# Two self-attentions of a two-layer transformer kernel written anew as one pipeline over steps of four heads

## The chip, the cores and the metric

The kernel runs on one core of one Trainium2 chip. The metric is the device time of one execution in microseconds; the kernel before was timed three times. The profile is of one more execution, taken by the hardware profiler. Engine names are those of the profile: PE is TensorE's matmul and PEld its weight load, DVE is VectorE, ACT is ScalarE, POOL is GpSimd, SP is SyncE, which here issues the DMAs.

## The reference

Two transformer layers on x of 16 batches, 256 tokens, 128 channels, with a context of 1601 rows. What matters here are the two self-attentions, one in each layer; each has 16 heads, and both are causal in different ways (cut to the core):

```python
# layer 0: head size 8 (C = 128)
att = einsum('bhqd,bhkd->bhqk', q, k) * scale
att = where(tril, att, -inf)                 # mask ahead of the softmax
y = einsum('bhqk,bhkd->bhqd', softmax(att), v)
# layer 1: head size 32 (16 heads, 512 columns of q, k and v)
a = softmax(einsum('bhsd,bhtd->bhst', q, k) * D ** -0.5)
a = a * (t > s)                              # mask behind the softmax, sums over all keys
o = einsum('bhst,bhtd->bhsd', a, v) @ li1_w + li1_b
```

All other parts (two cross-attentions, the norms, three feed-forwards, a quantized feed-forward) are the same in both kernels.

## The kernel before, in words

The stages run one after the other, each in a block of its own: norms n0, self-attention a0 (head size 8), cross-attention c0, feed-forward f0, context norms, norms n1, self-attention a1 (head size 32), f1, norms n2, cross-attention c1, f2, and the quantized f3. `layers` (L3473) calls them. The profile leaves the number in a name out, so a0 and a1 both show as `a_...` and the two are told apart by line: a0 is `attention_in_bf16_parts` (L1020 to L1858), a1 is `attention` (L180 to L1018). The cross-attentions show as `c_...`.

In both self-attentions the 16 batches are the outer loop (two batches to a turn of a hardware loop, eight turns), and a batch has four steps of four heads, 64 steps in all. Scores are made transposed, keys on the partitions, in two key tiles (kt) of 128 keys by four heads by 256 queries. So that exponentials don't overflow, the row maxima of the scores are subtracted first: they are found from a second, untransposed score product, turned to a row by TensorE, and written as two more rows of the stacked queries QS.

One step, in the order of TensorE's queue:

- `score` (a0 L1588/L1591, a1 L755): the scores of this step's two key tiles into psS; ScalarE's exponential (L1436, L612) turns each tile into E.
- `score_maxima` (L1549/L1552, L723) of the **next** step, into the ring of PSUM slots psA, two heads to a job; VectorE reduces each job (L1775, L934) and makes the bf16 parts of the maxima.
- `maxima_rows` (L1564, L736) of the next step, behind those parts; VectorE places them in QS (L1790, L950). Only then can the next step's `score` begin, so finding the maxima, placing them, scoring and exponentials stand in one row.
- `weigh` (L1615, L770/L777): E times the values into psO; ScalarE copies psO to Y (L1448, L624). In a1 GpSimd first multiplies the diagonal block of E by a mask (L518, four calls a key tile), and TensorE makes the sums of the exponentials over both key tiles in psD (`add_rows`, L786).

Once a batch, in its first step, the next batch's queries and keys are projected (L682/L684), cut in parts, written to DRAM scratch and read back in stacked form (`stack`, L421 and L438) by SP. At a batch's last step the next values are projected (L695) and copied, and the batch is finished on the spot: VectorE inverts the sums (L963, L1803), spreads them (stream shuffles), multiplies Y, TensorE makes the output product (L809, L1644), VectorE adds the residue. TensorE's queue goes on with the next batch's first `score` only behind that output product:

```python
if g == NG - 1:
    if not final:
        values_out(values())
    output(b)
```

## Time and profile before

| what | us |
|---|---|
| three runs: median (lowest to highest) | 6612.25 (6598.54 to 6613.89) |
| the profiled execution: its own time | 6612.28 |
| its span from the first to the last instruction | 6610.6 |
| stage a0, from its first instruction to the next stage's | 50.5 to 749 |
| stage a1 | 2879 to 3783 |
| stage c0 (its steps) | 849 to some 2400 |
| stage c1 (its steps) | some 4060 to 6110 |

Over the whole span PE is busy 78%, DVE 61%, ACT 40%, POOL 28%; these are means over stages with different limits, and a matmul's end is modelled, so a busy PE is not PE at its peak. The granted clock of a stretch is TensorE's, 1.00 for 2.4 GHz and 0.50 for 1.2 GHz. In a timeline the columns are start, length, engine, line, operation, output and inputs, count, and in brackets the idle time of the engine just before with what ended it.

### The profile page before, as it was taken

How to read it: one execution, taken by the hardware profiler on the slowest of the kernel's cores; microseconds unless marked ns; L12 is line 12 of the kernel's file. 1: busy time of each engine (PE TensorE's matmuls, PEld its weight loads, DVE VectorE, ACT ScalarE, POOL GpSimd, SP SyncE). 2: the span in 40 equal slices, each digit the busy share in tenths (PEclk: the TensorE clock that was granted, in tenths of full speed). 3: DMA queues.
4: the chain of work that ended last, by engine and by line, in shares of the span. 5: the costliest groups of instructions: out<-in, count | busy, mean ns of one | idle time of the engine just before them, and what ended most of it. 6: DMA issues, size and time to landing. Idle time of an engine off the chain costs nothing. (4 is left out here: it accounts for less than half of the span.)

```text
span 6610.6 us, 118940 instructions
## 1 busy us (share of the span) xinstructions
PE 5132.5 (78%) x40849; PEld 3256.4 (49%) x40849; DVE 4050.2 (61%) x8634; ACT 2639.5 (40%) x3382; POOL 1841.4 (28%) x1602
## 2 busy tenths in 40 slices
PE   4777499999999976227677656999999999998541
PEld 3555355555555545125455434555655555655311
DVE  4555478778778753645444445666666666665448
ACT  1222145555555541212222222555555555554320
POOL 1000000000000012212222213666666666666100
PEclk9777689999999987557788676999999999999765
DMA  1111112212212200334444203443444334432000
GB/s 36 29 29 29 43 40 56 64 43 54 64 44 52 61 4 5 75 70 96 95 95 96 67 1 87 103 105 98 102 102 104 99 101 105 102 101 66 6 0 13
DMA packets 330669, 420.03 MB, mean 64 GB/s; under 512 B 95432, under 2 KB 213072, under 8 KB 328144
## 3 DMA queue, kind: packets, MB, share of 16 engines
q1 hardware_dynamic: 328912, 407.29, 25.7%
q10 hardware_dynamic: 1280, 6.56, 0.4%
q8 instruction: 278, 4.55, 0.3%
q14 instruction: 199, 1.63, 0.1%
HBM read 160.55 MB, written 95.70 MB: 39 GB/s over the span
## 5 line engine op out<-in xcount | busy, mean ns | idle before, releaser
L2682 DVE TENSOR_REDUCE c_maxima<-c_psA 128x1 f32<-128x512 f32 (+1 forms) x3328 | 2075.3, 664 | 724.1 <-PE c_psA L2456 675.6
L2321 ACT ACTIVATE YT<-c_psS 128x1024 f32<-128x1024 f32 (+1 forms) x1664 | 1633.5, 1021 | 1301.1 <-PE c_psS L2482 642.4
L2456 PE MATMUL c_psA<-c_KS,c_QS 96*128 96x512 f32 (+1 forms) x4096 | 1253.5, 394 | 118.4 <-DVE c_KP L2659 51.3
L2237 POOL TENSOR_TENSOR c_sums<-c_sums,YT 128x1024 f32<-128x1024 f32 x448 | 1063.0, 2373 | 93.4 <-POOL c_sums L2237 76.3
L2456 PEld LDWEIGHTS c_psA<-c_KS,c_QS 96*128 96x128 f32 x4096 | 663.2, 192 | 545.8 <-issue 263.4
L2499 PE MATMUL c_psO<-YT,XO 128*32 128x256 f32 (+1 forms) x9984 | 771.2, 389 | 2.2 <-ACT YT L2321 1.8
L2486 PE MATMUL c_psS<-c_QS,c_KS 98*128 98x256 f32 (+1 forms) x3328 | 505.9, 290 | 7.9 <-issue 7.1
L2482 PE MATMUL c_psS<-c_QS,c_KS 98*128 98x512 f32 (+1 forms) x1664 | 496.4, 411 | 6.8 <-issue 6.5
L2486 PEld LDWEIGHTS c_psS<-c_QS,c_KS 98*128 98x128 f32 (+1 forms) x3328 | 443.6, 186 | 85.6 <-issue 42.4
L2499 PEld LDWEIGHTS c_psO<-YT,XO 128*32 128x32 f32 (+1 forms) x9984 | 234.5, 108 | 352.1 <-issue 240.5
L518 POOL TENSOR_TENSOR a_EM<-a_E,later 128x128 f32<-128x128 f32 x512 | 215.0, 455 | 555.7 <-ACT a_E L612 555.7
L2482 PEld LDWEIGHTS c_psS<-c_QS,c_KS 98*128 98x128 f32 (+1 forms) x1664 | 288.9, 186 | 117.9 <-issue 41.6
L934 DVE TENSOR_REDUCE a_maxima<-a_psA 128x2 f32<-128x512 f32 x256 | 172.0, 688 | 232.4 <-PE a_psA L723 232.0
L2659 DVE TENSOR_TENSOR c_KP<-c_psA,c_KP 128x512 fp32r<-128x512 f32 (+1 forms) x256 | 135.3, 571 | 208.2 <-ACT c_KP L2286 208.2
L1436 ACT ACTIVATE a_E<-a_psS 128x1024 f32<-128x1024 f32 (+1 forms) x128 | 103.6, 810 | 373.5 <-PE a_psS L1591 373.5
L2499 PE MATMUL c_psO<-YT,A 128*32 128x256 f32 (+1 forms) x3328 | 245.2, 392 | 0.0
L2430 PE MATMUL c_psA<-c_kv,c_wk 64*128 64x256 f32 (+1 forms) x1120 | 187.2, 399 | 54.5 <-DMA c_kv<-context_normed 26.4
L2217 POOL TENSOR_TENSOR c_den<-c_den,c_Y 128x256 f32<-128x256 f32 x32 | 23.5, 735 | 700.7 <-ACT c_Y L2360 700.7
L2445 PEld LDWEIGHTS c_psA<-c_wv,c_kv 64*128 64x128 f32 (+1 forms) x2080 | 160.3, 186 | 91.0 <-issue 91.0
L612 ACT ACTIVATE a_E<-a_psS 128x1024 f32<-128x1024 f32 x128 | 128.5, 1022 | 182.8 <-PE a_psS L755 182.6
L2445 PE MATMUL c_psA<-c_wv,c_kv 64*128 64x128 f32 (+1 forms) x2080 | 186.7, 287 | 18.8 <-DVE c_maxima L2682 3.3
L2919 PE MATMUL n_psT<-ident,n_z 128*128 128x128 f32 x96 | 23.6, 428 | 216.5 <-DVE n_z L2835 216.5
(303 smaller groups left out, 7121.0 us busy)
## 6 DMA issues: line engine op xcount, KB each, us to landing
c_KS<-c_KP SPq DMA_DIRECT2D x1536, 64.0 KB, 2.0
c_KS<-c_KP SPq DMA_DIRECT2D x768, 72.1 KB, 2.1
c_KS<-c_k_parts SPq DMA_DIRECT2D x48, 800.5 KB, 10.8
c_k_parts<-c_KP SPq DMA_DIRECT2D x16, 1601.0 KB, 5.6
a_KS<-a_k_parts SPq DMA_DIRECT2D x48, 512.0 KB, 7.2
a_QS<-a_q_parts SPq DMA_DIRECT2D x48, 512.0 KB, 13.5
c_QS<-c_q_parts SPq DMA_DIRECT2D x192, 128.0 KB, 2.6
c_q_parts<-c_QP SPq DMA_DIRECT2D x80, 256.0 KB, 2.0
```

The lines of the kernel that those rows point to most:

```text
L518: ins = nc.gpsimd.tensor_tensor(EM[:, kt, hh, :], E[:, (g * KT + kt) % ER, hh, kt * P:kt * P + P], r.later[:, :], ALU.mult)
L934: nc.vector.tensor_reduce(dst, src, AX.X, ALU.max).then_inc(free[slot], 1)
L2237: nc.gpsimd.tensor_tensor(sums[:, :, :], before, E[:, (k * KT + q) % ER, :, :], ALU.add).then_inc(added, 1)
L2321: nc.scalar.activation(E[0:n, (k * KT + kt) % ER, :, :], psS[0:n, (k * KT + kt) % SR, :, :], ACT.Exp, scale=scale).then_inc(exped, 1)
L2430: ins = mm(psA[:, slot, piece:piece + n], wk[rows, group * P:group * P + P], kv[rows, kv_slot, at:at + n], start=True, stop=True)
L2445: ins = mm(psA[0:n, slot, j * P:j * P + P], kv[rows, kv_slot, at:at + n], wv[rows, group * P:group * P + P], start=True, stop=True)
L2456: ins = mm(psA[:, slot, j * n:j * n + n], QS[0:MAX_AT, slot_q, g if small else 0, hh, qt * P:qt * P + P], KS[0:MAX_AT, slot_k, g if small ...
L2482: ins = mm(out[:, h0:h0 + 2, :], KS[0:MAX_AT + 2, slot_k, k % NG, a:a + n], QS[0:MAX_AT + 2, slot_q, k % NG, h0:h0 + 2, :], start=True, st ...
L2486: ins = mm(out[:, hh, :], KS[0:MAX_AT + 2, slot_k, hh, a:a + n], QS[0:MAX_AT + 2, slot_q, 0, hh, :], start=True, stop=True)
L2499: ins = mm(psO[32 * hh:32 * hh + 32, 0, :], v, E[0:n, (k * KT + kt) % ER, hh, :], start=kt == 0, stop=kt == KT - 1, skip_group_check=True)
L2659: return nc.vector.tensor_tensor(dst, src, of.bitcast(F32), ALU.subtract)
L2682: nc.vector.tensor_reduce(maxima[:, qt, heads[0]:heads[0] + len(heads), c], src, AX.X, ALU.max).then_inc(free[job[0]], 1)
```

## The change

One function, `self_attention`, takes the place of `attention` and `attention_in_bf16_parts`. What it does:

- The maxima are made one step earlier: during step s TensorE makes the maxima products of step s+2 and turns the maxima of step s+1, and `score(s+1)` closes the step. The ring psA has three slots in both stages (before: two in a1).
- VectorE places the maxima of two heads and ScalarE of the other two (before: VectorE all four). VectorE's reductions give the negative maxima at once; a0 has three maxima jobs a step (before four), a1 four.
- The work of once a batch is spread over the batch's four steps: queries, keys, values, output product, one to a step. The output and the normalisation of batch b-1 run in the steps of batch b; values, Y and the stacked buffers are double. GpSimd sums the denominators and normalises Y (before: VectorE); VectorE still inverts and spreads. Queries and keys are projected two batches ahead.
- Four batches to a turn, the first batch's steps written out ahead of a loop of three turns, the last turn behind it.
- a0: stacked parts in F32R (three products) in place of bf16 (six products); the heads of a group share one stack of keys, and the stacked queries hold zeros for the other heads, so two heads are scored by one product of 512 columns; the biases of q and k are added by ScalarE and VectorE while they take the products out, the value and output biases are folded into one row that is added to X once.
- a1: the mask is one GpSimd call a key tile (128x512, with the mask copied for four heads); GpSimd adds the two tiles of exponentials (`add_tiles`, 128x1024), and TensorE makes the sums from that one tile, in the second half of psO, behind the weighing. One ScalarE copy takes both halves of psO. E lies in r.XO, and the result goes to r.QT in place of r.XO; f1 reads it there.

On TensorE, a step of a1 before (one without projections; psD holds the sums, psO the weighed values), from the maxima products to the end:

```order
L723 MATMUL a_psA<-a_KS,a_QS 128x256 x2
L793 REGISTER_ALU
L786 MATMUL a_psD<-a_E,group_hot 32x256 x4
L777 MATMUL a_psO<-a_EM,a_V 32x128 x4
L723 MATMUL a_psA<-a_KS,a_QS 128x256 x2
L729 REGISTER_ALU
L666 REGISTER_ALU
L736 MATMUL a_psA<-identb,a_max_parts 2x128 x8
L793 REGISTER_ALU
L786 MATMUL a_psD<-a_E,group_hot 32x256 x4
L770 MATMUL a_psO<-a_E,a_V 32x128 x4
L777 MATMUL a_psO<-a_EM,a_V 32x128 x4
```

and a step of a1 in the change (L685 the maxima products, L646 a projection, L731 the sums, L706 the next step's scores):

```order
L668 MATMUL a_psA<-identb,a_max_parts 2x128 x8
L685 MATMUL a_psA<-a_KS,a_QS 128x256 x2
L638 REGISTER_ALU
L685 MATMUL a_psA<-a_KS,a_QS 128x256 x6
L638 REGISTER_ALU
L646 MATMUL a_psA<-a_xk,a_wk 128x256 x4
L738 ISA
L740 MATMUL a_psO<-XO,a_V 32x128 x4
L745 MATMUL a_psO<-a_EM,a_V 32x128 x8
L731 MATMUL a_psO<-XO,group_hot 32x256 x4
L694 REGISTER_ALU
L706 MATMUL a_psS<-a_QS,a_KS 128x256 x8
```

The row of the maxima (L668) stands ahead of the maxima products (L685) and not behind them, the two groups of sums became one, and the next scores come last. On GpSimd, a step of a1 before (L518 the mask):

```order
L516 ISA
L518 TENSOR_TENSOR a_EM<-a_E,later 128x128 x4
L516 REGISTER_ALU
L518 TENSOR_TENSOR a_EM<-a_E,later 128x128 x4
```

and in the change, the last step of a batch (L432 the masks, L439 the addition, L461 the denominators):

```order
L432 TENSOR_TENSOR a_EM<-XO,a_later_heads 128x512
L50 REGISTER_ALU
L432 TENSOR_TENSOR a_EM<-XO,a_later_heads 128x512
L50 REGISTER_ALU
L439 TENSOR_TENSOR XO<-XO 128x1024
L423 ISA
L423 COPY a_xq<-QT 128x256
L425 REGISTER_ALU
L425 COPY a_xk<-YT 128x256
L50 ISA
L461 TENSOR_TENSOR a_den<-a_den,a_Y 128x256
```

Eight masking calls became two, and an addition of 128x1024 stands behind them, ahead of everything that the next step's masks wait behind.

The core of the diff, a1's part of the new functions (lines that only rename are left out):

```diff
+                def mask(at, kt):
+                    wait_apart(pool, r, exped, SR + KT * at.s + kt + 1)
+                    if kt == 0:
+                        wait_apart(pool, r, pv, at.s + 2)
+                    nc.gpsimd.tensor_tensor(EM[:, kt, :, :], E[:, (at.k * KT + kt) % ER, :, kt * P:kt * P + P],
+                                            later[:, :, :], ALU.mult).then_inc(masked, 1)
+                def add_tiles(at):
+                    first, second = (E[:, (at.k * KT + kt) % ER, :, :] for kt in range(KT))
+                    wait_apart(pool, r, masked, KT * (at.s + 1))
+                    nc.gpsimd.tensor_tensor(first, first, second, ALU.add).then_inc(added, 1)
...
+                    if not small:
+                        for kt in range(KT):
+                            mask(at, kt)
+                        add_tiles(at)
+                    if at.after_batch and at.g in (1, 2):
+                        normalize(at.b - 1, 1 - at.par, 2 * (at.g - 1))
...
+                    if at.source:
+                        source(at.b + 3, 1 - at.par)
+                    sum_group(at)
...
+            def _(act):
+                def exps(s, k):
+                    act.wait_ge(pv, s + 1)
+                    for kt in range(KT):
+                        act.wait_ge(scored, KT * s + kt + 1)
+                        nc.scalar.activation(E[:, (k * KT + kt) % ER, :, c0:T], psS[:, kt, :, c0:T],
+                                             ACT.Exp, scale=scale).then_inc(exped, 1)
+                def step(t, k, last):
+                    if at.next_step:
+                        ring.take()
+                        place_maxima(at.ahead(1), ring.take())
...
+                    act.wait_ge(pv, at.s + 3)
...
+                        nc.scalar.activation(Y[:, at.par, at.g:at.g + 2, :], psO[:, :, :], ACT.Copy).then_inc(y_out, 1)
+                    if at.next_step:
+                        exps(at.s + 1, k + 1)
...
+            def _(pe):
+                def sum_tiles(at):
+                    pe.wait_ge(added, at.s + 1)
+                    for hh in range(HG):
+                        ins = mm(psO[32 * hh:32 * hh + 32, 1, :], r.hot[:, at.g, :], E[:, (at.k * KT) % ER, hh, :],
+                                 start=False, stop=True, skip_group_check=True)
+                    ins.then_inc(pv, 1)
+                def step(t, k, last, value_jobs):
+                    if at.next_step:
+                        rows = maxima_rows(at.s + 1)
+                    if at.after_next:
+                        g, slot, fills = at.ahead(2)
+                        if g == 0:
+                            wait_apart(pe, r, stacked[slot], 16 * STACK_DMAS * (fills + 1))
+                    if small:
+                        weigh_upto_own(at, 0)
+                        score_maxima(at.ahead(2), some)
+                        weigh_upto_own(at, 1)
+                    else:
+                        score_maxima(at.ahead(2), some)
+                    if at.queries:
+                        project(wq, xq, at.par)
+                    if at.keys:
+                        project(wk, xk, at.par)
+                    if at.values:
+                        value_jobs = values(1 - at.par)
+                    if at.out:
+                        output(at.b - 1, 1 - at.par)
+                    if not small:
+                        weigh_later(at)
+                        sum_tiles(at)
+                    if at.next_step:
+                        for job in rows:
+                            pe.wait_ge(free[job[0]], emptied(job))
+                        score(at.s + 1, at.ahead(1))
...
-        attention_in_bf16_parts(nc, r, "a0", own, D=8, cross=False, mask="before", kv_src=r.QT, resid=r.X, dest=r.X)
+        self_attention(nc, r, "a0", own, D=8, kv_src=r.QT, resid=r.X, dest=r.X)
-                attention(nc, r, "a1", own, D=32, cross=False, mask="after", kv_src=r.YT, resid=r.A, dest=r.XO)
+                self_attention(nc, r, "a1", own, D=32, kv_src=r.YT, resid=r.A, dest=attended)
```

## Rows read from the trace of the kernel before

**Rows 1.** The page's first line.
```profile
span 6610.6 us, 118940 instructions
```
**Rows 2.** Windows: length, busy us (instructions) of each engine, clock, DMA share; a0, a1.
```profile
50.50:749.00 698.50, 497.44 (x4160) 354.02 (x4160) 371.86 (x860) 149.22 (x256) 48.91 (x96) 0.76 0.15 28
2879.00:3783.00 904.00, 618.26 (x4736) 436.82 (x4736) 423.96 (x833) 218.21 (x295) 228.28 (x544) 0.76 0.42 94
```
**Rows 3.** Instructions of line L1436 (a0): min/median/max ns, first and last start.
```profile
L1436 ACT ACTIVATE a_E<-a_psS x128: 592/810/1024, 95.0 to 735.2; 128x1024 f32<-128x1024 f32 x64, 128x512 f32<-128x512 f32 x64
```
**Rows 4.** Instructions of line L612 (a1), as above.
```profile
L612 ACT ACTIVATE a_E<-a_psS x128: 1017/1023/1026, 2938.6 to 3766.6; 128x1024 f32<-128x1024 f32 x128
```
**Rows 5.** Timeline of ACT in a0, two ordinary steps and a batch boundary.
```profile
317.65 0.38 ACT L1448 ACTIVATE a_Y<-a_psO 128x256 f32<-128x256 f32 x1 [1.41 <-PE a_psO L1615]
...
323.27 0.38 ACT L1448 ACTIVATE a_Y<-a_psO 128x256 f32<-128x256 f32 x1 [1.41 <-PE a_psO L1615]
...
330.30 0.38 ACT L1448 ACTIVATE a_Y<-a_psO 128x256 f32<-128x256 f32 x1 [1.18 <-PE a_psO L1615]
...
344.50 1.02 ACT L1436 ACTIVATE a_E<-a_psS 128x1024 f32<-128x1024 f32 x1 [12.26 <-PE a_psS L1591]
```
**Rows 6.** Timeline of ACT in a1, a batch boundary and an ordinary step.
```profile
3352.04 0.38 ACT L624 ACTIVATE a_Y<-a_psO 128x256 f32<-128x256 f32 x1 [4.55 <-PE a_psO L777]
...
3364.75 1.02 ACT L612 ACTIVATE a_E<-a_psS 128x1024 f32<-128x1024 f32 x1
...
3385.53 0.38 ACT L624 ACTIVATE a_Y<-a_psO 128x256 f32<-128x256 f32 x1 [6.17 <-PE a_psO L777]
...
3393.46 0.38 ACT L624 ACTIVATE a_Y<-a_psO 128x256 f32<-128x256 f32 x1 [4.92 <-PE a_psO L777]
```
**Rows 7.** Groups by line and shape, POOL: busy us, mean ns, idle before.
```profile
L2237 POOL TENSOR_TENSOR c_sums<-c_sums,YT 128x1024 f32<-128x1024 f32 x448 | 1063.0, 2373 | 93.4 <-POOL c_sums L2237 76.3 <-ACT YT L2321 10.4 <-POOL c_xq L2198 6.6
...
L518 POOL TENSOR_TENSOR a_EM<-a_E,later 128x128 f32<-128x128 f32 x512 | 215.0, 455 | 555.7 <-ACT a_E L612 555.7
...
L2204 POOL TENSOR_TENSOR c_Y<-c_Y,c_spread 128x512 f32<-128x512 f32 x64 | 81.7, 1277 | 198.5 <-DVE c_spread L2715 133.1 <-DVE c_max_parts L2691 60.1 <-POOL c_Y L2204 5.4
...
L2221 POOL TENSOR_TENSOR c_den<-c_den,c_Y 128x256 f32<-128x256 f32 x48 | 35.2, 733 | 441.1 <-ACT c_Y L2364 441.1
```
**Rows 8.** Groups by line and shape, ACT and DVE.
```profile
L934 DVE TENSOR_REDUCE a_maxima<-a_psA 128x2 f32<-128x512 f32 x256 | 172.0, 688 | 232.4 <-PE a_psA L723 232.0
...
L950 DVE CAST a_QS<-a_psA 2x512 fp32r<-2x512 f32 x128 | 83.7, 692 | 37.9 <-PE a_psA L736 37.9
...
L2364 ACT ACTIVATE c_Y<-c_psO 128x512 f32<-128x512 f32 x64 | 38.3, 598 | 94.4 <-PE c_psO L2499 94.4
...
L1809 DVE TENSOR_TENSOR a_Y<-a_Y,A 128x1024 f32<-128x1024 f32 x16 | 19.6, 1225 | 0.5
```
**Rows 9.** Timeline of PE in a1, pieces at granted clock 1.00.
```profile
3325.31 0.64 PE L723 MATMUL a_psA<-a_KS,a_QS 96*128 96x256 f32 x4
3325.79 0.64 PE L755 MATMUL a_psS<-a_QS,a_KS 98*128 98x256 f32 x4
...
3367.04 1.99 PE L684 MATMUL a_psA<-a_kv,a_wk 128*128 128x256 f32 x8 [0.75 <-DVE a_QP L918]
...
3371.59 0.64 PE L786 MATMUL a_psD<-a_E,group_hot 128*32 128x256 f32 x8
3372.04 0.40 PE L777 MATMUL a_psO<-a_EM,a_V 128*32 128x128 f32 x8
```
**Rows 10.** Timeline of PE in c0: F32R products of 66 columns, clock 1.00.
```profile
1017.98 1.08 PE L2456 MATMUL c_psA<-c_KS,c_QS 96*128 96x66 f32 x8
```
**Rows 11.** Timeline in a1: the issue of a stack, the product that waits for it.
```profile
2910.93 1.40 SPq L438 DMA_DIRECT2D a_KS<-a_k_parts  x3
...
2929.07 1.19 PE L723 MATMUL a_psA<-a_KS,a_QS 96*128 96x256 f32 x4 [24.21 <-DMA a_QS<-a_q_parts]
```
**Rows 12.** Timeline of PE in c1 behind a turn of the hardware loop.
```profile
4606.82 1.43 PE L2486 MATMUL c_psS<-c_QS,c_KS 98*128 98x256 f32 x5 [3.87 <-issue]
```

More of the change, by code:

```diff
@@ L295, in attention @@
[L295 to L302 removed]
+        KP = sb("KP", [P, GU, 2, T], F32R)
@@ L567, in _ @@
-                values()
-                if not stepwise:
-                    source(1)
-                ring.take(len(max_jobs) + ROW_JOBS)
+                pool.sem_inc(summed, 1)
+                source(0, 0)
+                source(1, 1)
+                pool.wait_ge(copied, 2 * COPIES)
+                if not small:
+                    for hh in range(HG):
+                        ins = nc.gpsimd.tensor_copy(later[:, hh, :], r.later[:, :])
+                    ins.then_inc(later_made, 1)
+                    pool.wait_ge(later_made, 1)
@@ new lines, in output @@
+                def output(b, par):
+                    pe.wait_ge(normed, 2 * (b + 1))
+                    slot = take()
+                    for qt in range(QT):
+                        out = psA[:, slot, qt * C:qt * C + C]
+                        for g in range(NG):
+                            ins = mm(out, Y[:, par, g, qt * P:qt * P + P], wo[:, g, :], start=g == 0, stop=small and g == NG - 1)
+                        if not small:
+                            ins = mm(out, r.onesr[0:1, 0:P], bo[0:1, :], start=False, stop=True)
+                    ins.then_inc(full[slot], 1)
@@ L869, in turn, with body @@
+                def body(t, last):
                     ring.turn(t)
-                    for k in range(TB * NG):
-                        rows = step(t, k, last, rows)
+                    jobs = []
+                    for k in range(NG, LAST + (0 if last else NG)):
+                        jobs = step(t, k, last, jobs)
                     if not last:
+                        for _ in range(PAD):
+                            pe.sem_inc(full[take(apart=True)], 1)
                         ring.done()
-                    return rows
@@ new lines, in step @@
+                def step(t, k, last):
+                    at = At(t, k, last)
+                    if at.next_step:
+                        place_maxima(at.ahead(1))
+                    if at.after_next:
+                        take_maxima()
+                    if at.queries:
+                        low(QP, 0, (at.b + 2) * 2 * UQ)
+                    if at.keys:
+                        low(KP, 1, (at.b + 2) * 2 * UQ + UQ)
+                    if at.values:
+                        ring.take(VJ)
+                    if at.after_batch and at.g == 0:
+                        invert(at.b - 1)
+                    if at.after_batch and at.g in (1, 2):
+                        spread_sums(at.b - 1, 2 * (at.g - 1))
+                    if at.out:
+                        output(at.b - 1)
```

1744 lines of the change are left out of this document (463 added, 1281 removed).

## The prediction

> **What bounds the kernel now.** The page's first line comes first, then the windows of the two stages, then the first and last exponential of each stage, then the timeline of ScalarE inside them. The span is 6610.6 us [rows 1]; the execution it belongs to took 6612.28, which is the median of the runs (6612.25), so a sum made against the one stands for the other. Only two windows are touched: a0 with 698.5 us and a1 with 904.0, a quarter of the span [rows 2]. In neither is an engine full: PE is busy 497 of 698 and 618 of 904 us (at a mean clock of 0.76), DVE 354 and 437, ACT 372 and 424, POOL 49 and 228. So waiting from engine to engine is the bound, not work.
>
> The exponentials date the steps, 128 of them for 64 steps. In a0 they start from 95.0 to 735.2 [rows 3]: 640.2 / 64 = 10.0 us a step, with 44.5 us of set-up ahead and 13.8 behind. In a1 from 2938.6 to 3766.6 [rows 4]: 12.9 us a step, 59.6 ahead and 16.4 behind. An ordinary a0 step is much shorter, 323.27 - 317.65 = 5.62, but from the last Y of a batch to the first exponential of the next pass 344.50 - 330.30 = 14.2 us, 12.26 of them ScalarE waiting for the scores [rows 5]. a1 has the same two kinds: 3393.46 - 3385.53 = 7.93 for a step, 3364.75 - 3352.04 = 12.7 at a boundary [rows 6]. The reader is to see that the mean step lies far above the ordinary one: projections, cutting, the inversion and the output product stand in one row with the scores once a batch, and so do the maxima in every step.
>
> **What the change does to a1.** The maxima go one step earlier, and the work of once a batch is dealt out over four steps, so neither stands in the row any more. What remains as a loop from step to step is E, and on GpSimd this loop gets longer. One turn of it: sums on TensorE 0.64, the length of eight of them before [rows 9]; ScalarE's copy of both halves of psO, as a 128x512 copy, 0.60 [rows 8] (the first key tile's scores, 0.48 [rows 9], run beside it); the first exponential 1.02 [rows 4]; two masks of 128x512, as the 128x512 product, 1.28 each (four masks of 128x128 would be 1.82) and the addition of 128x1024 2.37 [rows 7]. The second exponential runs beside the first mask. Sum 7.19. To it come six handovers: three on GpSimd, which idled 93.4 / 448 = 0.21 us ahead of each addition of c1 [rows 7], and three that I estimate at 0.1, half of that; 0.9 in all. So 8.1 us. The second key tile's sums that TensorE is spared are at most half of 0.64; in the loop the addition with its handover, 2.58, takes their place. The price of the addition is thus not hidden: its cover would be other work of the same step, and there is none that the next scores could go ahead with.
>
> The other engines lie beneath. TensorE at the full clock: 16 products of 256 columns at 0.12 for maxima and scores, 1.92; sums 0.45; 8 of 128 columns for the row and 12 for weighing at 0.05, 1.0 [rows 9]; and of queries, keys, values and output one a step, each as long as the projection's 1.99 [rows 9], 2.0. That is 5.4 us of 8.1, and 10.8 at half the clock. VectorE: four reductions at 0.69, one placing at 0.69 [rows 8], and some 2 us estimated for the rest, none of it above the 1.2 us of a 128x1024 addition: 5.5. GpSimd has once a batch two normalisations of 1.28, three additions of 0.73 [rows 7] and copies; they stand behind the addition in its queue, where GpSimd waits 2.8 us a step for sums, copy and exponential, so they are hidden by that gap. If the gap closed, they would cost some 6 / 4 = 1.5 us a step.
>
> Clock: it stood at 0.76 on average with its idle stretches [rows 2]. I take one step in ten at half the clock, 10.8 in place of 8.1: +0.3, so 8.4 us a step. The turns of the loop go from eight to four; each shows 3.87 us of idle time in c1 [rows 12], 15.5 in all. Set-up 59.6 + 3 for a second batch's projections (two batches are needed before the first step; the stacks run one behind the other), end 17. a1: 62.6 + 64 x 8.4 + 15.5 + 17 = **633** us, against 904.0: -271.
>
> **a0.** No mask and no addition; the queue of TensorE sets the step. Scores: two key tiles with, in all, ten products' worth of 256 columns at 0.12, 1.2. Row 0.4, weighing 0.5 [rows 9]. Maxima: four masks and four F32R products of 256 columns, 0.96, and four F32R products of 128 columns, whose price no row shows. From below it is 0.06 (half of 256 columns). From above: F32R products of 66 columns follow each other some 0.11 us apart, 1.08 for eight with what the last one adds [rows 10], as slow as 256 columns, so 128 in proportion 0.21 to 0.24. I take 0.24, as 66 columns lie nearer than 256: 0.96. A quarter of queries, keys, values (0.5 each) and output (2.0): 0.9. Sum 4.9. VectorE has 3 reductions and a placing, 2.75 [rows 8], and an estimated 2.2 of small ones and shares: 5.0, as long as TensorE. Two engines that are both so full and wait for each other's slots don't meet their floor; four handovers a step at 0.2 give **5.8**. The ordinary step of before, 5.62 [rows 5], is about the same: what is won is the boundary. Set-up: the loads wait for the small fills only; 38 (36 to 45; it was 44.5). a0: 38 + 64 x 5.8 + 15.5 + 13.8 = **438** us, against 698.5: -260.
>
> The stacks are cut anew: 18.4 us from their issue to the product that waits for them (2929.07 - 2910.93, less or more) [rows 11]; they are issued at the end of a batch's third step and needed three steps later, 25 us in a1, 17.4 in a0. In a0 they hold a quarter of the bytes (by their shapes 3 DMAs of 128 KB and 12 of 32, against 6 of 512), so they should be there in time; in a1 there are 7 us to spare. So nothing is added. f1, which reads another buffer, and the other stages stay as they are.
>
> The sum: 6612.3 - 260 - 271 = **6080 us**.
>
> **A rule beside the trace.** On GpSimd an addition of 128x1024 takes 2373 ns [rows 7], on VectorE 1225 [rows 8]. The Trainium skill (GPSIMD Engine Reference, introduction) calls GpSimd the wrong choice for ordinary elementwise arithmetic, where VectorE is roughly twice as fast; the two rows agree. By that rule this change puts its longest new operation on the wrong engine: on VectorE the loop would be 1.15 us shorter, some 73 us over 64 steps, 6007 in place of 6080, if VectorE's queue had it ready in time.
>
> **The rivals**, each with its chance at the end.
> - *The clock stays at its mean of 0.76.* Then 0.48 of the time is at 1.2 GHz. a0: 4.9 / 0.76 = 6.4 for the work alone, with waits 7.8, +2.0 x 64 = 128. a1: half the steps at 10.8, (8.1 + 10.8) / 2 = 9.5, +70. Time 6280. For it: the clock before was 0.76 in both windows though the engine was busy 70% [rows 2], and a step of a1 still has 2 to 3 us in which TensorE waits. Against: the long idle stretches, 12 to 14 us at a boundary, are the ones that go. 0.17.
> - *The stacks come late in a1.* DMA share there was 0.42 [rows 2]; if they took 30 us, 16 batches would wait 5 us each: 6160. 0.08.
> - *Cheaper handovers and narrow products.* Handovers of 0.1 in a1 and 128 columns at 0.06 in a0: 64 x (0.8 + 0.7) = 96 less, 5985. 0.12.
> - *Slower: the addition is paid, the boundary is not won.* If the first scores of a batch still waited for its stacks or for the output, with the boundaries as they were, the loop would bear 2.58 us of addition and handover less 0.45 of sums, 64 x 2.1 = +136: 6745. It decides if less than 0.25 of the 531 us come. Against it: in the new order the projections stand two batches ahead and the output in the last step of the next batch. 0.02.
> - *Slower: GpSimd and VectorE hinder each other.* Masks and addition are 4.93 us a step; to eat 531 us over 64 steps they would need 8.3 more, 2.7 times their length. In c1 448 additions came to a mean of 2373 ns beside a VectorE at work [rows 7], so no more than 0.01. The Trainium skill (GPSIMD Engine Reference, Specifications) says that GpSimd shares its SBUF interfaces with VectorE and that they contend when VectorE has two SBUF inputs or a two-port mode; if that came to a quarter of the 4.93, 1.2 us a step, the sum would be 6160, which lies in the range.
>
> **How the numbers follow.** 0.60 for the forecast, whose own range is 6020 to 6140 (0.9 us a step of either stage, one way and the other). The clock takes in the cases above, up to 6250 of its 6280; cheap handovers those below: 5985 to 6250. Some 0.3% (20 us) is the least that a measurement of this kernel tells from no change, and only the slower rivals and a small chance beside them come near or past it: faster 0.97, same 0.01, slower 0.02.
>
> **What would show it.** a1: exponentials 8 to 8.5 us apart, GpSimd's chain mask, mask, addition 4.9 to 5.5 us without a break, then TensorE's sums released by the addition; no ScalarE wait over 10 us at a batch's end. a0: steps near 5.8 with TensorE and DVE both above 80%; its window some 440 us, a1's some 635. Clock above 0.9 in both. Wrong: 0.76 again (first rival); a wait of TensorE for DMA ahead of the maxima (second); steps of a1 of 10 us and more with the clock at 1.00, or a boundary of 12 us still there. If a0 has steps under 5.2, the F32R products of 128 columns were the overpriced term.

## The result, and the profile after

Four runs of the changed kernel have a median of 6063.55 us (6056.23 to 6076.48), beside 6613.07 for the kernel before: a ratio of 0.9175 with a 95% interval of 0.9153 to 0.9197, 550 us less. The forecast was 6080, in a range of 5985 to 6250. The profiled execution took 6059.01 us.

The windows of the two stages, with the columns of [rows 2]: a0 whole, its steps alone, a1 whole, its steps alone.

```profile
span 6057.3 us, 115315 instructions
```

```profile
50.50:441.80 391.30, 341.56 (x3218) 240.59 (x3218) 274.63 (x599) 173.77 (x304) 81.82 (x97) 0.96 0.18 56
83.80:427.00 343.20, 320.94 (x3113) 224.47 (x3115) 252.04 (x557) 170.65 (x297) 76.47 (x89) 0.99 0.18 55
2572.50:3235.00 662.50, 503.54 (x4232) 358.80 (x4232) 403.97 (x673) 257.05 (x353) 404.05 (x324) 0.84 0.58 129
2631.70:3216.60 584.90, 472.02 (x4094) 335.09 (x4092) 381.30 (x640) 248.79 (x340) 394.27 (x310) 0.87 0.59 130
```

a0 fell from 698.5 to 391 us and a1 from 904 to 662.5 [rows 2]: 307 + 241.5 = 549 of the 553 us between the two profiled executions. The other stages stand where they were, to 5 us. The two stages are now unlike each other. In the steps of a0, PE is busy 320.94 of 343.20 us (94%) at a granted clock of 0.99: the engine is full. In a1 no engine is: PE 81% at a clock of 0.87, GpSimd 67%.

The exponentials of the two stages, as in [rows 3] and [rows 4]:

```profile
L564 ACT ACTIVATE YT<-a_psS x128: 591/809/1025, 83.8 to 426.3; 128x1024 f32<-128x1024 f32 x64, 128x512 f32<-128x512 f32 x64
L564 ACT ACTIVATE XO<-a_psS x128: 1017/1021/1025, 2631.7 to 3214.7; 128x1024 f32<-128x1024 f32 x128
```

A step of a0 takes 5.4 us on average (median 5.04), against 10.0 [rows 3]. A step of a1, from one first exponential to the next, takes 9.24 (583 us over 63 of them), against 12.9 [rows 4]; the shortest take 7.8, many 9.2, four 11.7 to 12.9, and two 18 and 19. By the place of a step in its batch, medians in us:

| step of a batch | a0 before | a0 after | a1 before | a1 after |
|---|---|---|---|---|
| first | 11.51 | 4.88 | 13.64 | 7.97 |
| second | 5.61 | 5.47 | 8.70 | 9.25 |
| third | 6.26 | 4.88 | 10.58 | 8.57 |
| last | 18.01 | 6.23 | 19.74 | 9.20 |

The first and the last step, in which the work of once a batch stood, give 18.4 of the 19.9 us won a batch in a0 and 16.2 of 17.7 in a1. The two between changed by -0.1 and -1.4 us in a0 and +0.6 and -2.0 in a1, though each now carries a piece of that work.

A stretch of a1, GpSimd, VectorE and ScalarE (a timeline as in [rows 5]; lines of other work left out):

```profile
2998.25 2.35 POOL L439 TENSOR_TENSOR XO<-XO 128x1024 f32<-128x1024 f32 x1 [0.18 <-POOL a_EM L432]
2998.43 2.21 DVE L890 CAST a_max_parts<-a_neg_max 128x8 bf16<-128x8 f32 x1
...
3000.67 0.17 DVE L891 TENSOR_TENSOR a_max_parts<-a_neg_max,a_max_parts 128x8 bf16<-128x8 f32 x1
...
3000.76 0.44 DVE L915 STREAM_SHUFFLE a_spread<-a_rden 128x256 f32<-128x256 f32 x1
...
3001.73 1.28 POOL L444 TENSOR_TENSOR a_Y<-a_Y,a_spread 128x512 f32<-128x512 f32 x1 [1.13 <-DVE a_spread L915]
3002.01 1.94 ACT L564 ACTIVATE XO<-a_psS 128x1024 f32<-128x1024 f32 x2
...
3003.54 0.73 POOL L461 TENSOR_TENSOR a_den<-a_den,a_Y 128x256 f32<-128x256 f32 x1 [0.53 <-PE a_psA L685]
...
3004.76 2.49 POOL L432 TENSOR_TENSOR a_EM<-XO,a_later_heads 128x512 f32<-128x512 f32 x2 [0.49 <-POOL a_den L461]
...
3007.43 2.34 POOL L439 TENSOR_TENSOR XO<-XO 128x1024 f32<-128x1024 f32 x1 [0.18 <-POOL a_EM L432]
```

The same cast in both kernels, minimum, median and maximum in ns (L941 in a1 before; L890 in both stages after):

```profile
L941 DVE CAST a_max_parts<-a_neg_max x64: 173/174/446, 2933.0 to 3761.7; 128x8 bf16<-128x8 f32 x64
L890 DVE CAST a_max_parts<-a_neg_max x128: 174/175/2317, 77.7 to 3201.3; 128x8 bf16<-128x8 f32 x128
```

What to see: the cast of the maxima (L890) has 8 elements a partition and takes 0.17 us where it does not wait; in the stretch above it takes 2.21 and ends at 3000.64, as the addition on GpSimd does (3000.60). The shuffles (L915) stand behind the cast in VectorE's queue; GpSimd's normalisation (L444) waits for them (1.13), the denominators stand behind it, and the masks (L432) begin at 3004.76, 1.7 us after the exponential that they wait for (one of the two that began at 3002.01, 1.02 long). Averaged over a1, the first mask of a step begins 0.47, 1.36, 1.01 and 1.02 us behind its exponential in a batch's four steps, where 0.27 is the least.

### The profile page after: what moved, and what is told of

The parts are those of the page before. It is cut to its first block and busy times, and to the rows that moved or that the text cites. A ratio compares the mean times of both kernels' runs of the same rounds, so it can differ in the third digit from the quotient of the medians.

```text
span 6057.3 us, 115315 instructions
## 1 busy us (share of the span) xinstructions
PE 4856.7 (80%) x39403; PEld 3062.9 (51%) x39403; DVE 3934.5 (65%) x8213; ACT 2703.0 (45%) x3488; POOL 2050.6 (34%) x1382
## 5 line engine op out<-in xcount | busy, mean ns | idle before, releaser
L1587 PEld LDWEIGHTS c_psA<-c_KS,c_QS 96*128 96x128 f32 x4096 | 662.5, 191 | 541.7 <-issue 259.7
L885 DVE TENSOR_REDUCE a_neg_max<-a_psA 128x2 f32<-128x512 f32 (+1 forms) x448 | 284.2, 685 | 91.0 <-PE a_psA L685 88.5
L685 PE MATMUL a_psA<-a_KS,a_QS 96*128 96x256 f32 (+1 forms) x1024 | 213.8, 332 | 55.1 <-ACT a_QS L554 22.4
L685 PEld LDWEIGHTS a_psA<-a_KS,a_QS 96*128 96x128 f32 x1024 | 159.8, 209 | 88.6 <-ACT a_QS L554 31.3
L900 DVE CAST a_QS<-a_psA 2x512 fp32r<-2x512 f32 x128 | 89.2, 697 | 160.2 <-PE a_psA L668 157.7
```

What stands on the lines that cost most here:

```text
L685: ins = mm(out[:, j, :], QS[0:MAX_AT, sl, g * HG + hh, qt * P:qt * P + P], KS[0:MAX_AT, sl, g if small else g * HG + hh, 0:n], start=not s ...
L885: nc.vector.tensor_reduce(neg_max[:, qt, heads[0]:heads[0] + len(heads)], psA[:, job[0], 0:len(heads) * n].rearrange("p (h k) -> p h k", k=n),
L1587: ins = mm(psA[:, slot, j * n:j * n + n], QS[0:MAX_AT, slot_q, g if small else 0, hh, qt * P:qt * P + P], KS[0:MAX_AT, slot_k, g if small ...
```

## The experiments

Each is an edit to the changed kernel (6063.55 us) and goes to a1, where nothing else is said. Steps are read from the first exponential of each. The ratio is to the kernel before, timed again beside each run; differences in us are between medians, and one of some 10 us lies within the spread.

**1. TensorE makes the sums from both tiles, no addition.**

```diff
-                        add_tiles(at)
...
-                    pe.wait_ge(added, at.s + 1)
-                    for hh in range(HG):
-                        ins = mm(psO[32 * hh:32 * hh + 32, 1, :], r.hot[:, at.g, :], E[:, (at.k * KT) % ER, hh, :],
-                                 start=False, stop=True, skip_group_check=True)
+                    for kt in range(KT):
+                        for hh in range(HG):
+                            ins = mm(psO[32 * hh:32 * hh + 32, 1, :], r.hot[:, at.g, :], E[:, (at.k * KT + kt) % ER, hh, :],
+                                     start=False, stop=True, skip_group_check=True)
```

> The addition on GpSimd is taken out of the second self-attention; TensorE makes the sums from both tiles of exponentials (eight products in place of four). In the changed kernel the steps there are 9.25 us apart on average. Theory 1 (the step is the serial loop sums, copy, exponential, mask, mask, addition): 2.35 us of addition and 0.2 of handover leave the loop, some 0.2 of sums come in, and the casts that VectorE holds while GpSimd works are held by a mask (1.27) at most, so that the masks are no longer late (up to 0.6 a step): 6.2 to 6.8 us a step, TensorE at 5.9 close beneath; 160 to 190 us less, 5875 to 5905 us. Rival 2 (the step is set by TensorE's clock and its work): 0.45 us more of work a step, 6060 to 6090 us.

5978.0 us, ratio 0.9051 (0.9037 to 0.9065). Steps of 7.42 and in a batch's last step 8.51, nearly without exception, at a clock of 0.97. The direction is theory 1's, half its size: the addition does lengthen the step, but what comes next lies at 7.4 and not at the 5.9 us at which the expectation put TensorE's work. That work was put too low: in run 5, where TensorE hardly waits, the step takes 6.9. The rest is a wait, which one row of its TensorE shows:

```profile
2858.84 0.73 PE L684 MATMUL a_psA<-a_KS,a_QS 96*128 96x256 f32 x4 [0.56 <-ACT a_QS L553]
```

Maxima products wait for a slot until ScalarE has placed its half of the maxima, which stands behind two exponentials. The 1.1 us of the last step is the output product: from 2850.91 to 2853.81, 2.9 us in place of a projection's 1.9.

**2. VectorE: inversion and shuffles ahead of the cast.**

```diff
-                def take_maxima():
+                def take_maxima(between=None):
...
+                    if between is not None:
+                        between()
                     for job in ring.latest(SLOTS):
                         dve.wait_ge(free[job[0]], emptied(job))
                     order.link(nc.vector.tensor_copy(max_parts[:, :, :, 0], neg_max[:, :, :]))
...
+                    def sums():
+                        if at.after_batch and at.g == 0:
+                            invert(at.b - 1)
+                        if at.after_batch and at.g in (1, 2):
+                            spread_sums(at.b - 1, 2 * (at.g - 1))
+                    early = not small and at.after_next
...
-                        take_maxima()
+                        take_maxima(sums if early else None)
...
+                    if not early:
+                        sums()
```

> Only VectorE's order in the second self-attention: the inversion and the shuffles of the sums stand ahead of the cast of the maxima, and not behind it. Theory 1 (the cast waits until GpSimd's addition ends, up to 2.3 us; behind it the shuffles and the inversion come late, so GpSimd normalises late, and the next masks start late by 0.47, 1.37, 1.0 and 1.02 us in a batch's four steps, where 0.27 is the least): the casts stay as long as they are, the masks start 0.3 to 0.5 us behind their exponential in all steps; 16 x (3.86 - 1.6) = 36 us less, 6020 to 6035 us. Rival 2 (the lateness is GpSimd's own work, the normalisation of 1.27 and the denominators of 0.73, whenever it is released): at most 10 us less, 6050 to 6063 us.

6003.77 us, ratio 0.9094 (0.9082 to 0.9106): 60 us less, for the order of five instructions a batch. Steps are 7.96, 7.80, 7.89 and 8.09 us (medians by place in the batch), and the steps of 11.7 to 12.9 us are gone, but not the two turns (18.4, 17.7).

```profile
2918.19 2.36 POOL L439 TENSOR_TENSOR XO<-XO 128x1024 f32<-128x1024 f32 x1 [0.18 <-POOL a_EM L432]
...
2918.44 0.44 DVE L917 STREAM_SHUFFLE a_spread<-a_rden 128x256 f32<-128x256 f32 x1
...
2919.12 1.45 DVE L892 CAST a_max_parts<-a_neg_max 128x8 bf16<-128x8 f32 x1
2920.51 1.27 POOL L444 TENSOR_TENSOR a_Y<-a_Y,a_spread 128x512 f32<-128x512 f32 x1
...
2920.61 1.20 DVE L893 TENSOR_TENSOR a_max_parts<-a_neg_max,a_max_parts 128x8 bf16<-128x8 f32 x1
```

The cast waits as before, and the subtraction behind it now waits for the normalisation; the shuffle runs while GpSimd adds, and the normalisation starts at once. So theory 1 holds, and by more than its 36 us. The first masks are now 0.43 us late on average, 0.96 before; and with the late masks went steps at a low clock, which I had not priced. In the changed kernel 22 of a1's 63 steps have a mean granted clock below 0.95, here 11, and the steps as a whole stand at 0.94:

```profile
2630.30:3160.00 529.70, 434.58 (x4089) 306.63 (x4086) 409.04 (x640) 248.68 (x341) 393.27 (x309) 0.94 0.65 144
```

**3. Next scores and exponentials ahead of this step's sums.**

```diff
+                    if at.next_step:
+                        for job in rows:
+                            pe.wait_ge(free[job[0]], emptied(job))
+                        score(at.s + 1, at.ahead(1))
                     if not small:
                         weigh_later(at)
                         sum_tiles(at)
-                    if at.next_step:
-                        for job in rows:
-                            pe.wait_ge(free[job[0]], emptied(job))
-                        score(at.s + 1, at.ahead(1))
```

On ScalarE `exps` of the next step moves ahead of the copy to Y in the same way.

> The addition stays on GpSimd. In the second self-attention TensorE makes the next step's scores ahead of this step's weighing and sums, and ScalarE the next exponentials ahead of this step's copy; E has room for two steps. So exponentials no longer wait for the addition. Theory 1 (the serial loop sets the step, not the work of an engine): the step falls from 9.25 to what GpSimd works, 2.55 + 2.35 + 0.2 and a quarter of two normalisations, three denominators and copies (5.9), with handovers 6.9 to 7.3; 125 to 150 us less, 5910 to 5940 us, GpSimd over 90% busy. Rival 2 (TensorE's clock sets it): no change, 6050 to 6075 us.

6011.77 us, ratio 0.9105 (0.9091 to 0.9119): 52 us less, where theory 1 said 125 to 150. Steps of 6.8, 7.9, 7.6 and 9.2. The loop was cut and another took its place (timeline, other engines' lines left out):

```profile
2879.25 2.38 POOL L439 TENSOR_TENSOR XO<-XO 128x1024 f32<-128x1024 f32 x1 [0.18 <-POOL a_EM L432]
...
2881.69 0.64 PE L733 MATMUL a_psO<-XO,group_hot 128*32 128x256 f32 x8 [0.86 <-POOL XO L439]
...
2882.47 0.60 ACT L594 ACTIVATE a_Y<-a_psO 128x512 f32<-128x512 f32 x1 [0.93 <-PE a_psO L733]
...
2883.25 0.72 POOL L461 TENSOR_TENSOR a_den<-a_den,a_Y 128x256 f32<-128x256 f32 x1 [0.38 <-ACT a_Y L594]
...
2884.47 2.51 POOL L432 TENSOR_TENSOR a_EM<-XO,a_later_heads 128x512 f32<-128x512 f32 x2 [0.49 <-POOL a_den L461]
```

The exponentials are there early, but the denominators wait for ScalarE's copy of this step's sums and the masks stand behind them in GpSimd's queue: from the end of the addition to the masks 2.84 us.

**4. Eight batches to a turn, in both stages** (`TB = 8`).

> Eight batches to a turn of the hardware loop in place of four, in both self-attentions: no jump back is left in the loop (two in each stage before). Theory 1 (a jump back costs the 8.84 us in which TensorE waits for nothing that the profile shows, and a step at half the clock behind it, 10 us in all, in the second self-attention, and 1 to 3 in the first): 20 to 26 us less, 6035 to 6043 us. Rival 2 (what costs is to bring in code that has not run yet, whether by a jump or straight on; there is now more of it): such waits stand elsewhere in the stages, 6055 to 6090 us.

6032.86 us, ratio 0.9128 (0.9116 to 0.9141): 31 us less. The steps of 18.2 and 19.2 us became 7.8, which is 22 us. The rest is not accounted for: in the profiled executions a1's steps take 17 us less in all, as others came out longer, and a0's 2 us less, while this run's profiled execution (6051.38) is the slowest of its five and only 8 us below that of the changed kernel. In the changed kernel the rows at the two turns of a1 are

```profile
2818.93 1.01 PE L668 MATMUL a_psA<-identb,a_max_parts 128*2 128x128 bf16 x8 [8.84 <-issue]
...
2976.77 1.01 PE L668 MATMUL a_psA<-identb,a_max_parts 128*2 128x128 bf16 x8 [10.18 <-issue]
```

On TensorE nothing like it appeared elsewhere in a1 in the longer code, so rival 2 falls.

**5. Edits 1 to 4 together.**

> The four edits together: sums of both tiles on TensorE and no addition on GpSimd, inversion and shuffles ahead of the cast, next scores and exponentials ahead of this step's sums, eight batches to a turn. Theory 1 (with the serial loop cut and GpSimd at half load, TensorE's own work is left: row 0.45, maxima 1.9, one projection 1.9, scores 1.0, weighing 0.65, sums 0.85, so 6.7 us a step at the full clock): 6.5 to 7.0 us a step in the second self-attention, TensorE over 93% busy there, 5860 to 5900 us. Rival 2 (TensorE's waits for the slots of its ring stay as in the run without the addition, 7.4 us and 8.5 in a batch's last step): 5940 to 5965 us.

5932.84 us, ratio 0.898 (0.8966 to 0.8993), the fastest version of this study. Steps of 6.93, and 8.30 in the output's step; 7.09 on average, a little above what theory 1 said, and the time 33 us above its range. I had counted the output as a projection, and had taken off the turns twice. TensorE is the bound, busy 427.61 of 448 us at a clock of 0.99:

```profile
2631.00:3079.00 448.00, 427.61 (x4559) 325.78 (x4556) 332.48 (x640) 246.29 (x339) 241.83 (x243) 0.99 0.76 170
```

**6. The addition on VectorE**, at the end of its step; GpSimd only masks.

```diff
-                        add_tiles(at)
...
+                    if not small:
+                        first, second = (E[:, (at.k * KT + kt) % ER, :, :] for kt in range(KT))
+                        wait_apart(dve, r, masked, KT * (at.s + 1))
+                        nc.vector.tensor_tensor(first, first, second, ALU.add).then_inc(added, 1)
```

> The addition of the two tiles on VectorE in place of GpSimd, at the end of VectorE's step; nothing else. Theory 1 (the loop falls by 1.15 us, and the cast no longer waits for an addition on GpSimd, so that the masks aren't late): TensorE's queue with its slot waits is next at some 7.4 us, as in the run without the addition: 5960 to 5990 us. Rival 2 (only the shorter addition counts): 6063 - 73 = 5990 us or a little above. Rival 3 (VectorE becomes the bound: 5.6 us of work and 1.2 of addition, and its queue stands still until the masks are done, so the next placing comes late): 9.3 us a step or more, 6065 to 6150 us.

6144.14 us, ratio 0.9302 (0.9288 to 0.9316): 81 us slower than on GpSimd. Rival 3: the steps are 11.5, 10.0, 9.1 and 9.3 us (medians).

```profile
2853.57 2.50 POOL L432 TENSOR_TENSOR a_EM<-XO,a_later_heads 128x512 f32<-128x512 f32 x2 [1.17 <-ACT XO L563]
...
2858.31 0.69 DVE L874 TENSOR_TENSOR a_KP<-a_psA,a_KP 128x512 fp32r<-128x512 f32 x1 [0.17 <-ACT a_KP L536]
...
2859.59 1.22 DVE L960 TENSOR_TENSOR XO<-XO 128x1024 f32<-128x1024 f32 x1
2859.88 2.06 POOL L444 TENSOR_TENSOR a_Y<-a_Y,a_spread 128x512 f32<-128x512 f32 x1 [3.81 <-DVE a_spread L914]
2860.86 0.16 PEld L730 LDWEIGHTS a_psO<-XO,group_hot 128*32 128x32 f32 x8 [2.70 <-DVE XO L960]
```

The masks are done at 2856.07 and the addition begins at 2859.59, behind the cutting of the keys, which itself waits for projection and ScalarE. On VectorE the addition is 1.13 us shorter than on GpSimd, and it is 3.5 us late. The casts stay at 0.17 to 0.18 us here but for two of 0.29, as GpSimd has hardly anything running when they begin; now it is GpSimd's normalisation that takes 2.05 to 2.07 in place of 1.28, in 29 of 32 instances, beside VectorE's addition.

**7. The cast written as a reduction over one element**, in both stages.

```diff
-                    order.link(nc.vector.tensor_copy(max_parts[:, :, :, 0], neg_max[:, :, :]))
+                    order.link(nc.vector.tensor_reduce(max_parts[:, :, :, 0], neg_max[:, :, :].rearrange("p t (h o) -> p t h o", o=1), AX.X, ALU.max))
```

> Only the cast of the maxima to bf16 is written as a reduction over one element, which in the cross-attention's trace ran at its usual 0.18 us. Theory 1 (what GpSimd holds up is an instruction of VectorE with two inputs in SBUF as well as the plain cast; the subtraction behind it then waits in its place, up to 2.3 us): reductions 0.18, subtractions longer by what the casts were, time as before, 6050 to 6070 us. Rival 2 (only the plain cast is held): both stay below 0.2 us, the shuffles come in time, 6000 to 6015 us as with the shuffles ahead.

6037.71 us, ratio 0.9143 (0.9131 to 0.9156). The two lines of the maxima's parts, minimum, median and maximum in ns over both stages:

```profile
L890 DVE TENSOR_REDUCE a_max_parts<-a_neg_max x128: 165/166/169, 78.0 to 3173.6; 128x8 bf16<-128x8 f32 x128
L891 DVE TENSOR_TENSOR a_max_parts<-a_neg_max,a_max_parts x128: 170/171/2134, 78.2 to 3173.8; 128x8 bf16<-128x8 f32 x128
```

The reduction never waits; the subtraction, with two inputs in SBUF, does in its place (1.03 us on average in a1). That is theory 1's mechanism. The time lies between the two, 26 us less, with intervals that just touch (0.9153 and 0.9156): the masks are still late, by 0.90 us on average (0.96 before), but the steps of 11.7 to 12.9 us are gone, as in run 2. Why they went here is not settled.

**8. The second mask made twice** (the same values written again): a price for GpSimd's place in the loop.

```diff
+        again = None if small else sem("masked_again")
...
+                    if kt == 1:
+                        nc.gpsimd.tensor_tensor(EM[:, kt, :, :], E[:, (at.k * KT + kt) % ER, :, kt * P:kt * P + P],
+                                                later[:, :, :], ALU.mult).then_inc(again, 1)
+                        wait_apart(pool, r, again, at.s + 1)
                     nc.gpsimd.tensor_tensor(EM[:, kt, :, :], E[:, (at.k * KT + kt) % ER, :, kt * P:kt * P + P],
                                             later[:, :, :], ALU.mult).then_inc(masked, 1)
```

> GpSimd writes the second key tile's masked exponentials twice (the same values), 1.27 us and a handover of 0.18 more in each step of the second self-attention. Theory 1 (masks and addition stand in the serial loop): all of it is paid, 64 x 1.45 = 93 us, 6145 to 6170 us. Rival 2 (GpSimd has slack that hides it): 6060 to 6085 us.

6131.23 us, ratio 0.9278 (0.9264 to 0.9292): 68 us more. The shortest steps went from 7.80 to 9.24, by the 1.45 added; the mean went from 9.24 to 10.33, 0.36 less than that, of which 0.16 is that the masks come less late (0.80 us on average, 0.96 before); the rest is not accounted for. So the second mask stands in the loop with all of its length, and with it what comes before and behind it in the chain on GpSimd, the first mask and the addition; the addition's own part is what run 1 took out.

**9. Edit 3, and the denominators added up one step later.**

```diff
                         add_tiles(at)
+                        if k > 0:
+                            sum_group(At(t, k - 1, last))
...
-                    sum_group(at)
+                    if small:
+                        sum_group(at)
```

> As the run with the next scores first (addition on GpSimd), and the denominators of a step are added up on GpSimd one step later, behind the next step's addition. In that run a step was 8.25 us on average, 6.8 to 9.2, and GpSimd stood still from its addition until TensorE's sums and ScalarE's copy were done, then added the denominators, then masked. Theory 1 (a second loop took the place of the first: addition, sums, copy, denominators, masks): without the copy and the denominators in it, 6.9 to 7.4 us a step: 50 to 85 us below that run's 6012, so 5925 to 5960 us. Rival 2 (TensorE's work and slot waits set that run's step): 5995 to 6015 us.

6001.13 us, ratio 0.9083 (0.9067 to 0.9098): 11 us below edit 3, not 50 to 85, and the two intervals overlap. The time lies where rival 2 put it. Steps of 6.86, 8.4 to 11.3, 6.5 and 8.9 us.

**10. Edits 2, 3, 4 and 9; the addition stays.**

> The run before, and besides inversion and shuffles ahead of the cast and eight batches to a turn; the addition stays on GpSimd. Theory 1 (GpSimd's 6.9 us a step then set the second self-attention, with no turn and few late masks): 6.9 to 7.2 us a step, 5915 to 5940 us, level with the 5933 of the run without the addition, in which TensorE's 6.93 us and 8.3 in the output's step set it. Rival 2 (the cast that waits for the addition, 2.3 us of VectorE a step, now delays the maxima and with them TensorE's queue): 7.5 us a step or more, 5960 us or above.

6004.47 us, ratio 0.9093 (0.9078 to 0.9108). Neither theory: steps of 6.48, 6.7, 7.86, and one of 12 to 13 in 13 of the 16 batches. There, VectorE stands in its inversion for denominators that GpSimd adds only behind the step's addition, and the maxima stand behind the inversion:

```profile
2798.15 1.75 DVE L917 RECIPROCAL a_rden<-a_den 128x256 f32<-128x256 f32 x1 [3.15 <-POOL a_den L461]
...
2801.19 0.38 PE L675 MATMUL a_psA<-identb,a_max_parts 128*2 128x128 bf16 x4 [3.14 <-DVE a_max_parts L900]
```

It explains run 9 as well: by putting the denominators later I had moved the inversion with them. There the shuffles behind the inversion come late, and GpSimd's normalisation waits for them 45.6 us in all in a1, against 2.2 in run 3:

```profile
2886.21 1.27 POOL L444 TENSOR_TENSOR a_Y<-a_Y,a_spread 128x512 f32<-128x512 f32 x1 [3.38 <-DVE a_spread L922]
```

**11. As 10, the inversion one step later** (`at.g == 1` in place of 0).

> As the run of four edits with the addition kept, and the inversion of a batch's sums moved one step later, into the step of the first shuffles. In that run three of four steps took 6.5, 6.6 and 7.9 us and the second 13: there VectorE stood in its inversion for the denominators, which GpSimd adds only behind that step's addition, and the maxima behind it came late. Theory 1 (that wait alone makes the 13 us): all steps 6.5 to 7.9, 6.9 on average; 15 x 6 = 90 us less than 6004, so 5905 to 5925 us, below the 5933 of the run without the addition. Rival 2 (the wait only moves on: GpSimd now waits for the shuffles behind the inversion, and masks late): 5935 to 5990 us.

5939.19 us, ratio 0.8982 (0.897 to 0.8994): level with run 5. The steps of 13 are gone; the four places have 6.48, 7.09, 7.33 and 7.95 (medians), 7.21 on average, with some of 9: 65 us of the 80 to 100 that theory 1 said, at the lower end of rival 2. That TensorE's work sets run 9's step, its rival 2, falls with this, as the same products take less time here. The two whole versions, with the addition on GpSimd (run 11) and with the doubled sums on TensorE (run 5), cost the same.

## Why the prediction was right, and where not

- **The bound of before and what goes.** The boundaries left the row in both stages, as forecast: the last step of a batch went from 18.01 to 6.23 us in a0 and from 19.74 to 9.20 in a1. What the maxima's earlier place brought by itself is not measured; the second steps, which before held maxima but no projection or output, and now carry a projection, went from 5.61 to 5.47 us and from 8.70 to 9.25. ScalarE's wait of 12 us for scores at a batch's end [rows 5] is gone: its exponentials waited for scores 19.8 us in all, over both stages. No product in a1's steps waits for a DMA, so the stacks come in time (DMA share 0.59); their time from issue to product was 18.1 us by [rows 11], not 18.4, and nothing hangs on it.
- **a0: -307, forecast -260.** The sum of TensorE's work, 4.9, met 320.94 / 64 = 5.0 us measured. The step that failed is the surcharge for two full engines, 0.9 us: I took 5.8, and the step is 4.88 at two of a batch's four places, 5.47 and 6.23 at the others, and 5.4 on average with turns, so 0.4 above the work. That the sum of the work was met is partly luck. The F32R products of 128 columns were overpriced, by 0.48 us a step, and other terms priced too low by some 0.6 (timeline of PE in a0, clock 1.00):

```profile
201.42 0.64 PE L685 MATMUL a_psA<-a_KS,a_QS 96*128 96x128 f32 x4
202.53 0.28 PE L682 MATMUL a_psA<-neg_query_key,identb 128*128 128x256 bf16 x1 [0.46 <-DVE a_QS L900]
202.57 0.48 PE L685 MATMUL a_psA<-a_KS,a_QS 96*128 96x256 f32 x2
```

  A single product shows as 0.28, so four of 128 columns in 0.64 follow each other 0.12 us apart, not 0.24, and the second one of 256 columns 0.20 behind the first, where I took 0.12. The set-up was 33.3 (38), the clock 0.99.
- **a1: -241.5, forecast -271.** Set-up and end came out near the forecast (59.2 and 20.3 us for 62.6 and 17); the 30 us are in the steps. The loop, 8.1, was right: 7.80 to 8.09 measured in run 2, where the masks are hardly late, and the steps of 7.8 in the changed kernel. That masks lengthen it by all they take was shown with run 8. The step that failed is "they are hidden by that gap": normalisation, denominators and copies were to hide while GpSimd waits, and they would if VectorE sent its shuffles in time. It doesn't, since its cast waits for the addition. Run 2 took 60 us away by that order alone; the forecast had 64 x 0.3 = 19 us for steps at half the clock, and nothing for this. TensorE's work, which I put at 5.4 us beneath the loop, was too low as well: a step of run 5, where TensorE is busy 95%, takes 6.93, and 0.44 of it are the second sums, so some 6.5. At the full clock the loop still hid it.
- **The clock** came out as the forecast put it in a0 and below it in a1's steps, 0.87 for 0.9 and above. A step at half the clock cost more than the 10.8 us that I took from TensorE's work of 5.4. Two last steps of a batch, at a clock of 1.00 and of 0.50, with TensorE busy throughout the second:

```profile
2691.14:2700.30 9.16, 7.59 (x78) 5.76 (x77) 4.58 (x8) 3.08 (x5) 7.24 (x7) 1.00 0.89 167
3071.90:3084.78 12.88, 12.88 (x78) 10.33 (x78) 5.56 (x8) 3.13 (x6) 6.52 (x7) 0.50 0.94 169
```

  In run 2 the steps of 11.7 to 12.9 us went with the late masks, and in runs 1 and 5 the clock stood at 0.97 and 0.99. So part of the low clock came with TensorE's waits, and the low clock in turn lengthened the steps in which it stood.
- **Turns.** I took 3.87 us a turn and four turns in each stage. There are two jumps back in each. In a1 they cost 8.84 and 10.18 us of issue, with a stretch at a clock of some 0.6 behind: about 11 each, 22 us by run 4, where 15.5 were in the sum. In a0 the two steps with a jump take 8.0 and 9.0 us where 4.88 is the median, about 7 us in all for 15.5.
- **The two errors cancelled.** a0 came out 47 us below its forecast of 438 and a1 30 above its 633; the total is 17 us below 6080 by the median. That it lies closer to the forecast than either stage does is luck. Of the rival of cheap handovers and narrow products, the products came half true: 0.12 us, between the 0.06 of the rival and the 0.24 of the sum.
- **The rival on GpSimd and VectorE** had the right pair and the wrong victim. I looked at GpSimd's rows, which keep their length (the additions 2.35 us), and the price lay in a VectorE instruction of eight elements. The trace of before had it: in a1 the cast L941 took 0.17 us with GpSimd idle (49 times) and 0.36 to 0.45 beside a mask (15 times), ending 0.03 us behind it each time. With masks of 0.455 us it cost at most 0.28 us each time; with an addition of 2.35 it cost up to 2.14. The Trainium skill (GPSIMD Engine Reference, Specifications) says that GpSimd's SBUF interfaces are shared with VectorE and contended when VectorE has two SBUF inputs or a two-port mode. The runs agree, on the side of VectorE: the plain cast and the subtraction of two SBUF tiles waited for GpSimd's end; reductions (0.68 to 0.69 us in all 256 of a1), shuffles (0.43 to 0.46), the reciprocal (1.73 to 1.75) and additions and casts that read PSUM kept their length. Whether the cast ran in a two-port mode no run shows.
- **The addition on the other engine.** The forecast gave 73 us for it, if VectorE's queue had it ready in time. It had not: run 6 lost 81 us. The Trainium skill (GPSIMD Engine Reference, introduction) on elementwise work being twice as fast on VectorE agrees with the instruction's length (1.22 against 2.35). The kernel's time went the other way, as the place in a queue decided.

Open: why TensorE's clock fell in some steps of the changed kernel and not in others, where run 4's 31 us beyond the two turns lie, and how the 549 us divide among the parts of the change. The table of steps says in which steps they were won, but no run puts one part back, the maxima's earlier place or the spread of the work over four steps.

## What to carry to other kernels

Write the loop from step to step as a sum of rows and look for what stands behind its members in the same queue: the loop itself was right to 0.3 us, and the loss was in small instructions of another engine that were held by it and had others behind them. Before a long elementwise instruction goes to GpSimd, list VectorE's instructions that cast within SBUF or read two SBUF tiles, and put what others wait for ahead of them. When a loop is cut, price the next one before expecting the difference: runs 1, 3 and 9 each won about half of what was expected, or less.

## What the runs showed of the hardware

- A VectorE cast of 128x8 from SBUF to SBUF takes 0.17 us, and beside GpSimd up to 2.32: it ends 0.03 us behind the GpSimd instruction that runs when it starts. A subtraction with two SBUF inputs does the same (up to 2.34), and a reduction over one element in the cast's place does not (0.17 in all 128, run 7).
- The wait goes the other way too: in run 6 a GpSimd product of 128x512 took 2.06 us in place of 1.28 beside a VectorE addition of two SBUF tiles (1.22).
- A jump back of a hardware loop cost TensorE 8.84 and 10.18 us of issue in a1, more than twice the 3.87 of c1 [rows 12].
- A GpSimd instruction that follows another through a semaphore starts 0.18 us behind it (mask to addition, 64 times). A mask whose exponential is long done began 0.49 us behind the denominators ahead of it in the queue, in 28 of 47 steps.
